# Transposing x on arrival, and the weighted aggregation and the second expert layer in one program

**Profile.** One profiled execution on the slowest core, in us unless ns is written; L12 is line 12 of the kernel. 1 busy time (PEld: TensorE's weight loads), 2 busy tenths in 40 slices (PEclk: granted clock), 3 DMA queues, 4 the chain that ended last, 5 costly groups with the idle time before them and its releaser, 6 DMA issues. The chain is left out here.

```text
span 1286.7 us, 38176 instructions
## 1 busy us (share of the span) xinstructions
PE 1015.6 (79%) x14777; PEld 945.7 (74%) x14777; DVE 1038.5 (81%) x2134; ACT 765.5 (59%) x1374; POOL 412.2 (32%) x429
## 2 busy tenths in 40 slices
PE   4389999999999998837999337999991124899991
PEld 4389999999999997835888326888881013688881
DVE  6499888988789888866788589999996766688885
ACT  3477777876868894614666257777761223566650
POOL 3441111110100054477666304000003677766500
PEclk9999999999999999967999767999995557999996
DMA  6578757865177235612322376889941323322105
GB/s 261 182 296 312 284 193 283 330 238 182 43 272 271 76 109 198 219 48 88 116 80 72 97 284 247 360 354 372 361 161 34 111 79 90 114 85 81 48 15 164
DMA packets 61572, 231.89 MB, mean 180 GB/s; under 512 B 11758, under 2 KB 24348, under 8 KB 40552
## 3 DMA queue, kind: packets, MB, share of 16 engines
q1 hardware_dynamic: 52328, 212.79, 45.3%
q0 software_dynamic: 9088, 16.94, 3.9%
HBM read 206.16 MB, written 25.35 MB: 180 GB/s over the span
## 5 line engine op out<-in xcount | busy, mean ns | idle before, releaser
L1474 PE MATMUL banks<-rowops,m 128*128 128x130 f16 (+1 forms) x8192 | 475.3, 220 | 36.6 <-DVE m L1584 36.6
L1474 PEld LDWEIGHTS banks<-rowops,m 128*128 128x128 fp8e4 x8192 | 472.6, 97 | 38.3 <-issue 27.4
L1358 ACT ACTIVATE pos<-f1g,col_steep 128x512 fp8e4<-128x512 f32 x512 | 321.3, 712 | 52.4 <-DVE m L1578 52.2
L1923 PE MATMUL agg<-ry,ah 128*128 128x258 f16 x1024 | 174.6, 276 | 16.5 <-ACT accg L1830 9.7
L1923 PE MATMUL agg<-ry,al 128*128 128x129 f16 x1024 | 173.9, 221 | 0.0
L1824 ACT ACTIVATE ah<-adjg 128x2048 f16<-128x2048 f32 x64 | 122.1, 1913 | 46.9 <-PE agg L1923 46.9
L1863 DVE TENSOR_TENSOR al<-adjg,ah 128x2048 f16<-128x2048 f32 x64 | 144.8, 2319 | 4.8 <-ACT ah L1824 4.0
L802 ACT ACTIVATE h32b<-banksb,b1b 128x256 f32<-128x256 f32 x220 | 92.2, 471 | 66.4 <-PE banksb L900 66.4
L1923 PEld LDWEIGHTS agg<-ry,ah 128*128 128x128 f16 x1024 | 100.7, 98 | 32.2 <-issue 11.3
L1923 PEld LDWEIGHTS agg<-ry,al 128*128 128x128 f16 x1024 | 100.9, 99 | 0.0
L1305 POOL TENSOR_TENSOR vd<-xf,col_wd 128x512 f32<-128x512 f32 x16 | 20.8, 1302 | 233.1 <-DVE xf L1632 186.4
(11 more groups left out here) (364 smaller groups left out, 1735.9 us busy)
## 6 DMA issues: line engine op xcount, KB each, us to landing
adj<-in_adj SPq DMA_DIRECT2D x70, 1024.0 KB, 5.6
adjg<-in_adj SPq DMA_DIRECT2D x64, 1024.0 KB, 6.9
x<-in_adj SPq DMA_DIRECT2D x26, 1024.0 KB, 7.0
adj<-x_rows SPq DMA_DIRECT2D x39, 130.0 KB, 2.3
xgb<-x_rows SPq DMA_DIRECT2D x39, 130.0 KB, 2.3
wfb<-in_L_ffn_W SPq DMA_DIRECT2D x18, 256.0 KB, 3.3
f1g<-f_row SPq DMA_DIRECT2D x16, 256.0 KB, 4.7
rowops<-in_L_ffn_W SPq DMA_DIRECT2D x16, 256.0 KB, 2.7
```

Of the source, the lines that this page charges most:

```text
L1358: ins = nc.scalar.activation(pos[:, n % 2, i, :], f1g[:, kg % 2, :], ACT.Sigmoid, bias=steep[:, jt:jt + 1], scale=STEEP, saturate=False)
L1474: mm = nc.tensor.matmul(sums_of(kg, t, o), m[:, n % RING, j, t * P:(t + 1) * P], operand(k, q, j, o, h), start=first, stop=last, skip_grou ...
L1923: mm = nc.tensor.matmul(bank[t][:, 0:W if part else 2 * W], (ah, al)[part][:, q % RING, jt % CJ, t * P:(t + 1) * P], ry[:, jt, 0, :] if pa ...
```

**Starting point.**

- time, median of 3 runs: 1288.2 us
- profiled execution: time / span: 1288.4 us / 1286.7 us
- TensorE matmul busy: 1015.6 us (79%)
- VectorE / ScalarE / GpSimd busy: 1038.5 (81%) / 765.5 (59%) / 412.2 us (32%)
- mask products, L1474, 128x130 f16, x8192: 475.3 us
- aggregation products, L1923, x1024 of 258 and x1024 of 129 columns: 174.6 and 173.9 us
- low part of adj on VectorE, L1863, x64: 144.8 us, 2319 ns each
- high part of adj on ScalarE, L1824, x64: 122.1 us, 1913 ns each
- adj chunks of the aggregation, x64, 1024 KB: 6.9 us to landing (median)
- aggregation: program begins, first product of adj, last one ends: 751.0, 783.9, 968.6 us
- the last expert units' products end, the span ends: about 1259 us, 1286.7 us

**Task.**

```python
x = x + gnn0(layernorm(x), h0, a, temp, adj)
x = x + moe0(layernorm(x))           # 8 experts, 2 per token
x = x + gnn1(layernorm(x), adj)
x = x + moe1(layernorm(x))           # 8 experts, 2 per token, and one shared

# gnn0, what bears on the change
f1, f2 = x @ a[:F], x @ a[F:]
e = leaky_relu(f1 + f2.T, 0.2)
U = softmax(where(adj > 0, e, NEG_INF), axis=1)
# ... U @ x, a threshold, U @ feat, mixed with h0

# gnn1
scale = 1 / (sum(adj, axis=1) + beta)
agg = adj @ x + beta[:, None] * x
return scale[:, None] * agg @ kernel + bias

# moe1
rw = softmax(x @ Wr); topw, topi = top_k(rw, 2); topw = topw / sum(topw)
h = gelu(einsum('bsd,edf->bsef', x, W1p) + b1p)
out = gelu(x @ W1s + b1s) @ W2s + b2s + routed(h, W2p, b2p, topw, topi)
```

**Modification.** In the head, x itself is transposed and multiplied by `a`, and the mean and the reciprocal deviation are applied afterwards to f1 and f2 (with the column sums of `a`, by an all-ones product). The maximum of f2 and the f1 row of group 0 are spread over the partitions by products with the identity; the other f1 rows still go through DRAM. The residual additions on GpSimd are interleaved with the scaled rows, and x is saved at load 14 and not at load 6, so two slots of adj serve until then.

`aggregate` and `experts` become `aggregate_and_experts`. Four chunks of adj for it are loaded from the end of the attention on, a fifth at the start of the program; five slots go round. The products with the kernel and the first chunks go side by side. Of the four source tiles of a chunk three are split in f16 parts, now in three products of 129 columns, and the fourth is multiplied whole in f32. Beta is added on the diagonal of adj, the bias inside the product with the kernel. Weight splitting and three batches of the routing go between the steps, as in the first layer.

```diff
-        slot = [i % 4 if 8 <= i < NG * NQ - 4 else i % 2 for i in range(len(LOADS))]
+        slot = [i % 4 if SPARED <= i < NG * NQ - 4 else i % 2 for i in range(len(LOADS))]
...
-                f1_group(0)
                 f1_group(1)
-                sp.wait_ge(s_res, NG)
-                sp.dma_start(x_kept, x[:, :, :]).then_inc(s_saved, 16)
                 for i in range(EARLY + 2, NG * NQ):
                     if i % NQ == 6 and i // NQ >= 1:
                         f1_group(i // NQ + 1)
+                    if i == SPARED:
+                        sp.wait_ge(s_res, NG)
+                        sp.dma_start(x_kept, x[:, :, :]).then_inc(s_saved, 16)
                     load(i)
...
+                sp.wait_ge(s_pe, NB * NQ)
+                sp.wait_ge(s_num, NB)
+                for n in range(4):
+                    sp.dma_start(core.columns(n), io["adj"][n]).then_inc(core.s_ahead[n], 16)
...
+                nc.gpsimd.memset(ones, 1.0).then_inc(s_ones, 1)
+                pool.wait_ge(s_w, 1)
                 pool.wait_ge(s_xn, NG)
+                pool.wait_ge(s_xnT, NG)
                 pool.wait_ge(s_h0s, 1)
-                for g in range(NG):
-                    nc.gpsimd.tensor_tensor(tiles(x, g), tiles(x, g), h0[:, g * TPG:(g + 1) * TPG, :], ALU.add).then_inc(s_res, 1)
-                pool.wait_ge(s_fmax, 1)
-                nc.gpsimd.partition_all_reduce(fall[:, :], fmax[:, :], P, RMAX).then_inc(s_fall, 1)
...
-                for k in range(2):
-                    for g in range(NG):
-                        scaled_rows(k, g)
+                for g in range(NG):
+                    scaled_rows(0, g)
+                    nc.gpsimd.tensor_tensor(tiles(x, g), tiles(x, g), h0[:, g * TPG:(g + 1) * TPG, :], ALU.add).then_inc(s_res, 1)
+                for g in range(NG):
+                    scaled_rows(1, g)
...
-                core.rstd_scalar(1)
-                act.wait_ge(s_h0, 16)
-                act.wait_ge(s_cf, 1)
-                nc.scalar.activation(h0, h0, ACT.Copy, scale=cf[:, 1:2]).then_inc(s_h0s, 1)
                 for g in range(NG):
                     act.wait_ge(s_xnT, g + 1)
                     if g >= 2:
                         act.wait_ge(s_fs, g - 1)
                     nc.scalar.copy(xnt[g % 2], flat[g % TPG].rearrange("p (t f) -> p t f", f=P)).then_inc(s_xnc, 1)
+                    if g == 3:
+                        core.rstd_scalar(1)
+                act.wait_ge(s_h0, 16)
+                act.wait_ge(s_cf, 1)
+                nc.scalar.activation(h0, h0, ACT.Copy, scale=cf[:, 1:2]).then_inc(s_h0s, 1)
+                act.wait_ge(s_f1b, 1)
+                A.tick(nc.scalar.copy(f1g[:, 0, :], flat[2]))
...
-                    pe.wait_ge(s_xn, g + 1)
+                    pe.wait_ge(s_x[g // 2], 16)
                     if g >= TPG:
                         pe.wait_ge(s_xnc, g - TPG + 1)
                     for k in range(TPG):
-                        mm = nc.tensor.transpose(flat[g % TPG][:, k * P:(k + 1) * P], xf[:, g * TPG + k, :], core.id32[:, :])
+                        mm = nc.tensor.transpose(flat[g % TPG][:, k * P:(k + 1) * P], x[:, g * TPG + k, :], core.id32[:, :])
...
+                    if g == 0:
+                        pe.wait_ge(s_ones, 1)
+                        nc.tensor.matmul(flat[TPG + 1][:, 0:2], ones, a2[:, :], start=True, stop=True).then_inc(s_asum, 1)
                 pe.wait_ge(s_f1, 1)
+                for t in range(TPG):
+                    mm = nc.tensor.matmul(flat[2][:, t * P:(t + 1) * P], f1[:, t:t + 1].to_broadcast([P, P]), core.id32[:, :],
+                                          start=True, stop=True)
+                mm.then_inc(s_f1b, 1)
+                pe.wait_ge(s_fmax, 1)
+                nc.tensor.matmul(flat[3][:, 0:P], fmax[:, :].to_broadcast([P, P]), core.id32[:, :], start=True, stop=True).then_inc(s_fall, 1)
...
-                V.tick(nc.vector.tensor_copy(f1[:, :], fb[:, :, 0]))
-                V.link(nc.vector.tensor_copy(f2[:, :], fb[:, :, 1]))
+                for k, f in ((1, f2), (0, f1)):
+                    V.link(nc.vector.scalar_tensor_tensor(out=z[:, :], in0=core.mean[:, :], scalar=asum[:, k:k + 1], in1=fb[:, :, k],
+                                                          op0=ALU.mult, op1=ALU.subtract))
+                    V.link(nc.vector.scalar_tensor_tensor(out=f[:, :], in0=z[:, :], scalar=-1.0, in1=core.rstd[:, :],
+                                                          op0=ALU.mult, op1=ALU.mult))
+                    if k:
+                        nc.vector.tensor_reduce(fmax[:, :], f2[:, :], AX, ALU.max).then_inc(s_fmax, 1)
                 dve.sem_inc(s_f1, 1)
-                nc.vector.tensor_reduce(fmax[:, :], f2[:, :], AX, ALU.max).then_inc(s_fmax, 1)
                 V.tick(nc.vector.tensor_scalar(steep[:, :], f2[:, :], STEEP, None, ALU.mult))
+                dve.wait_ge(s_fall, 1)
+                V.link(nc.vector.tensor_reduce(fall[:, :], flat[3][:, 0:P], AX, ALU.max))
...
-def aggregate(core, io):
+def aggregate_and_experts(core, io, x_rows, y_tok, out_d):
...
     RING = 4
-    AHEAD = RING - 1
+    NORM = 2
+    TURNS = (19, 35, 51)
+    WEIGHTS = 4
...
+                for w in range(4):
+                    moe.sp_weights(sp, w, io["L1_ffn_W1"], io["L1_ffn_W2"])
+                for n in range(SLOTS, NC):
+                    sp.wait_ge(s_al, n - SLOTS + 1)
+                    sp.wait_ge(s_whole, n - SLOTS + 1)
+                    sp.dma_start(columns[n % SLOTS], io["adj"][n]).then_inc(core.s_ahead[n % SLOTS], 16)
+                    if n % 2 and 4 <= (n - SLOTS) // 2 < 2 * E:
+                        moe.sp_weights(sp, (n - SLOTS) // 2, io["L1_ffn_W1"], io["L1_ffn_W2"])
+                sp.wait_ge(s_pe, NC)
...
+                def part(n):
+                    act.wait_ge(core.s_ahead[n % SLOTS], (n // SLOTS + 1) * 16)
+                    if n % (NQ + 1) == 0:
+                        act.wait_ge(s_diag, n // (NQ + 1) + 1)
+                    if n >= RING:
+                        act.wait_ge(s_pe, n - RING + 1)
+                    nc.scalar.activation(ah[:, n % RING], columns[n % SLOTS][:, 0:CV], ACT.Copy).then_inc(s_ah, 1)
...
+                def diagonal(g):
+                    n = g * (NQ + 1)
+                    dve.wait_ge(core.s_ahead[n % SLOTS], (n // SLOTS + 1) * 16)
+                    for k in range(TPG):
+                        block_of = columns[n % SLOTS][:, k, k * P:(k + 1) * P]
+                        ins = nc.vector.scalar_tensor_tensor(out=block_of, in0=core.id32[:, :], scalar=beta[:, g * TPG + k:g * TPG + k + 1],
+                                                             in1=block_of, op0=ALU.mult, op1=ALU.add)
+                    ins.then_inc(s_diag, 1)
+                def part(n):
+                    dve.wait_ge(s_ah, n + 1)
+                    nc.vector.tensor_tensor(al[:, n % RING], columns[n % SLOTS][:, 0:CV], ah[:, n % RING], ALU.subtract).then_inc(s_al, 1)
+                def post(g):
+                    dve.wait_ge(s_pe, (g + 1) * NQ)
+                    V.link(nc.vector.reciprocal(sc[:, :, :], totals[g % 2]))
                     for k in range(TPG):
                         t = g * TPG + k
-                        ins = nc.vector.scalar_tensor_tensor(out=x[:, t, :], in0=num[:, k, 0:P], scalar=sc[:, k:k + 1],
+                        ins = nc.vector.scalar_tensor_tensor(out=x[:, t, :], in0=sums[g % 2][k][:, 0:P], scalar=sc[:, k // 2, k % 2:k % 2 + 1],
                                                              in1=x[:, t, :], op0=ALU.mult, op1=ALU.add)
                     V.link(ins)
+                    dve.sem_inc(s_done, 1)
                     core.stats_of_group(g)
...
+                part(0)
+                for g in range(NG):
+                    if g + 1 < NG:
+                        normalise(g + 1)
+                    lo(g)
+                    if g:
+                        lo_y(g - 1)
+                        part(g)
+                lo_y(NG - 1)
+                diagonal(1)
+                moe.v_gate(dve)
+                for n in range(NQ, NC):
+                    part(n)
...
+                    if n % (NQ + 1) == NQ - 1:
+                        diagonal(n // (NQ + 1) + 1)
+                    if n % NQ == 3:
+                        post(n // NQ - 1)
+                    if n % 2 == 0 and n // 2 - WEIGHTS < 2 * E:
+                        moe.v_weights(dve, n // 2 - WEIGHTS)
+                    for i, b in enumerate(TURNS):
+                        if n == b + 1:
+                            moe.v_norm(dve, i)
+                            moe.v_normalise(dve, i, 0)
+                        if n == b + 2:
+                            moe.v_normalise(dve, i, 1)
+                        if n == b + 4:
+                            moe.v_lo(dve, i, 0)
+                            moe.v_lo(dve, i, 1)
+                        if n == b + 9:
+                            moe.v_choose(dve, i)
```

(165 more changed lines are left out.)

281 lines of the change are left out of this document (103 added, 178 removed).

**Predicted.** Products were taken to bound pass one and the aggregation's chunks (3.0 us each). From 1288 us: head 10 less, stretch before the second layer's experts 80 less, aggregation 7 more, about 1205 us; range 1180 to 1228 us.

**Outcome.** The edit cost 1.2% of the run time.

The kernel after takes 1304.4 us (median of 4 runs, 1302.48 to 1304.56) where the kernel before took 1290.0 us beside it: a ratio of 1.012, 95% interval 1.0104 to 1.0137. Faster by 85 us was forecast; it is 14 us slower. The profiled execution took 1304.48 us, its span is 1302.5 us.

What follows compares the result with a forecast made beforehand.

Steps and rivals of the forecast that it cites:

- The stretch before the second layer's experts, 80 us less: Last aggregation product to first expert product, 109 us: routing under the aggregation gives it the first layer's 29 us form, 80 less.
- A chunk of adj at 3.0 us, bound by products: Aggregation loop: 36 products at 58 ns plus four in f32 at about 0.22 us make 3.0 us per chunk, 2.9 before.
- The aggregation only 7 us longer, its prelude overlapped: Second layer's aggregation, program's begin to last product: 225 us where 218 stand, the prelude being overlapped; 7 us more.
- The 27 us of other products: Aggregation: turns, kernel products and routing now sharing the product engine add about 27 us to 192 us of chunks.
- The head 10 us shorter, and kept through pass one: Attention head: turns need only x, starting at about 10 us for 16.09; 10 us less, lasting as products bound pass one.
- The way to the other side: Aggregation: f32 products break the f16 stream, column slots come late, 4.7 us per chunk, 109 us more, near 1310; slower 0.03.

**Why the prediction was wrong.**

The forecast was 1205 us; the kernel took 1304.4 us, 14 us more than before. The main cause: the routing of the second expert layer was moved under the aggregation, which shortened the stretch behind it by 87 us, but the aggregation grew by 79 us from its program's begin to its last product, where 7 us had been forecast, and the attention's mask products by 20 us. TensorE takes its work in order and stood at single steps whose input another engine had not made yet. With the routing's steps only moved a few chunks later 23 us came back, with one product moved ahead in the prelude 15.5 us, and with the old order and the early save in the head 21.3 us.

- **The stretch before the second layer's experts, 80 us less: right.** It fell from 108.9 to 22.2 us, 87 us less.
- **A chunk of adj at 3.0 us, bound by products: right.** Undisturbed chunks start 3.02 us apart with TensorE busy all the time; four f32 products take 0.94 us of these. Each is two instructions in the trace, which the forecast had not seen, but the time of four turns was the right measure.
- **The aggregation only 7 us longer, its prelude overlapped: this step failed.** It took TensorE's busy time (64 chunks of 3.0 us and 27 us of other products) for the length of the stage, as if overlapped work filled every gap. From the program's begin at 771.8 us to the last product at 1068.2 us it took 296 us where 225 were forecast.
  - *The prelude.* 192 and 27 of the 225 us leave 6 us up to the first product of adj; it came after 41.6 us (32.9 us before), with TensorE busy for 12 of them. The trace shows VectorE's operations at the start beside GpSimd's splitting of a bias, three of them at 2.92, 4.76 and 2.41 us where the kernel before has 0.19, 1.12 and 0.29; no run tried that. What was tried is the order: with each group's product put ahead of the next turn the first product of adj came after 35.3 us, and the kernel took 1288.9 us, 15.5 us less.
  - *The chunks.* The products of adj took 254.6 us: 193.3 us of chunks, 18.6 us more in the first five, which share TensorE with the prelude's turns and products, and 42.5 us around six places where TensorE's order holds the turn (a transpose of tokens) or the rank (a count per expert) of a routing batch. TensorE stood idle for 18.9 us at these places. With the routing's products placed two to four chunks later and the work unchanged the chunks took 225.2 us and the kernel 1281.4 us, 23 us less. So it was not the capacity of the other engines, of which VectorE was 70% busy. The Trainium skill, in "PSUM — Partial Sum Buffer", section "Engine vs sequencer instructions", says that matmuls start and complete in program order; the trace agrees, as the chunk behind a rank stood 7.59 us though its own operands were split.
  - *The 27 us of other products* came from no row of the trace, but were not the fault. Where nothing waits, a group's turn and product add 2.2 us to a chunk and a routing batch 1.7 us, which for eight groups and three batches makes some 23 us, an estimate from the chunk spacings of the two runs just told.
- **The head 10 us shorter, and kept through pass one: this step failed on both halves.** The turns did start at 10.4 us, as said, but the first mask product came only 2.8 us earlier. The forecast followed TensorE alone: the sums of f are ready at 30.9 us, and VectorE reads them only behind four adj tiles that wait for their loads, at 39.03 us (before: 37.65 us). Behind that, eight small operations of VectorE took 6.9 us beside GpSimd where they took 1.8 us before. Both were read from the trace and not tried on the chip. Then the mask products took 515.0 us for 494.8. The forecast saw the residual additions leave the chain and did not ask where they went: they now run on GpSimd beside the first six steps, which grew from 5.2 to 6.3 us, and they delay the save of x and with it two slots of adj. With the additions first, an early save and four slots from load 8 the kernel took 1283.0 us, 21.3 us less; with the additions first alone it was 8 us less by the ratios of the runs to the kernel before.
- **The way to the other side was named with the wrong mechanism.** It was said that f32 products break the stream and the five slots come free late, at 4.7 us per chunk, a figure that no row gave. The time came out, by luck, within 6 us of the 1310 us given there, but undisturbed chunks took 3.02 us with loads at 373 GB/s.

With these three changes together (the head put back, the routing later, the product ahead of the next turn) the kernel took 1247.5 us, 57 us below the kernel after and, by the ratio of the runs, 3.3% below the kernel before. That is still 42 us above the forecast. In that trace the head gave 2 us of 10, and from the program's begin to the last product of adj it took 260 us, 35 us above the 225: 35.5 us before the first product of adj and 224.9 us of them, 31.6 us above 64 chunks at 3.02 us. What is left was not tried apart.

**What to carry to other kernels.**

An overlap is not sized by the busy time of the engines: for each piece that is slipped into another engine's loop, ask on which step of which engine its input is made, and put it behind that step in the order of both. Here a turn placed one step ahead of the step of VectorE that makes its input waited 1.9 to 3.3 us, and placed one step behind it waited not at all; how far behind is best was not tried. A gain in one part of a chain counts only if the next reader on the path is free to take it; read that engine's order, not the first one's. What leaves the critical path goes somewhere: look at what runs beside it there, and at which buffers it now frees later.

**What the runs showed of the hardware.**

- VectorE and GpSimd slow each other. Beside GpSimd's f32 operations a VectorE mask operation took 1.52 us where it takes 0.69, the threshold of an adj tile 2.06 for 1.22, and GpSimd's own 1.42 to 2.02 for 1.03:

```profile
62.25 1.52 DVE L1464 TENSOR_TENSOR bytes<-kept,bytes 128x512 int32<-128x512 int32 x1
67.42 2.06 DVE L1392 TENSOR_SCALAR kept<-adj 128x2048 fp8e4<-128x2048 f32 x1
98.75 1.23 DVE L1392 TENSOR_SCALAR kept<-adj 128x2048 fp8e4<-128x2048 f32 x1
99.90 0.69 DVE L1464 TENSOR_TENSOR bytes<-kept,bytes 128x512 int32<-128x512 int32 x1
```

  The Trainium skill, in "SBUF — State Buffer", section "SBUF: two separate sides", tells of a port pair that one of the two holds for a whole instruction while the other waits. The trace agrees in the prelude of the aggregation: an operation of VectorE that took 0.29 us in the kernel before began 0.10 us after one of GpSimd, took 2.41 us, and ended 0.15 us after it.

```profile
786.59 2.36 POOL L447 TENSOR_TENSOR b2sb<-turned,b2hb 2x1152 f16<-2x1152 f32 x1
786.69 2.41 DVE L1858 SCALAR_TENSOR_TENSOR kerns<-kernf,kerns 128x128 f16<-128x128 f32 x1
```

- A wait of TensorE can cost more than itself. Behind five of the six places the next chunk took 4.56 to 5.48 us for 3.02, at a mean granted clock of 0.53 to 0.65, 9.6 us together. It need not: behind the sixth, a wait of 0.94 us, it took 3.05 us at 1.00, and with the product put ahead of the next turn in the prelude it took 3.02 us at 1.00 behind a wait of 3.3 us.
- One scatter of GpSimd that is 0.97 us elsewhere took 9.81 us while VectorE worked without a pause beside it (from 960.79 us in the kernel after). It was not on the path, and no run tried it.
